# Output projection of an attention block: 64 float32 products, or 192 products of high and low parts

### What is the reference?

```python
weights = jax.nn.softmax(scores / jnp.sqrt(jnp.float32(d_qk)), axis=-1)
attn = jnp.einsum('bhqk,bhkd->bhqd', weights, v)          # 16 heads of 128
out = attn.transpose(0, 2, 1, 3).reshape(B, S, H * D_H) @ W_O.T
...
x = x + out
x = x + 0.5 * _L0_ffn_ref(_layernorm(x, axis=-1), ...)    # 2 shared and 16 routed experts, top 2
```

### What was edited?

The projection is done in three passes with operands that are split in a high and a low part (`o_hi`, `o_lo`, `bb_hi`, `bb_lo`), in 16 chunks: a chunk is one head pair for the four token tiles of one half, 12 products. The first eight chunks are the first half of the tokens. GpSimd splits the weights `bb` ahead of the second expert stage's weights; ScalarE writes each chunk's high part and VectorE its low part, into a ring of six places. The first six chunks are split during the last head pair. All four token tiles of a half accumulate in one PSUM tile and are complete with the half's eighth chunk. `bb` itself now lies in the space of the queries of odd pairs, and the output parts in that of the query weights.

```diff
+NO = 6
+OUT_CHUNKS = [(half, p) for half in range(2) for p in range(NP)]
...
-        qw = sb("qw", [P, NP, 2, 3, P], F32R)
-        bb = sb("bb", [P, NP, D])
+        qw, o_hi, o_lo = shared(
+            "query_weights_or_split_outputs",
+            [("qw", [P, NP, 2, 3, P], F32R)],
+            [("o_hi", [P, NO, HALF], F32R), ("o_lo", [P, NO, HALF], F32R)])
+        bb_hi = sb("bb_hi", [P, NP, D], F32R)
+        bb_lo = sb("bb_lo", [P, NP, D], F32R)
         rzT = sb("rzT", [P, HALF // BT])
...
+            pool.wait_ge(flo_ready, 4)
+            pool.wait_ge(b_used, 2)
+            nc.gpsimd.tensor_copy(bb_hi[:], bb[:]).then_inc(b_split, 1)
+            pool.wait_ge(b_split, 1)
+            nc.gpsimd.tensor_tensor(bb_lo[:], bb[:], bb_hi[:].bitcast(F32), ALU.subtract).then_inc(b_split, 1)
...
-                def out_projection(t):
-                    pe.wait_ge(o_done, 2 * NP - (1 if t < HT else 0))
-                    if t >= 4:
-                        pe.wait_ge(x_attn, t - 3)
-                    for p in range(NP):
-                        ins = nc.tensor.matmul(ps[t % 4 // 2][:, t % 2, 0:D], oT[:, p, t * P:(t + 1) * P], bb[:, p, :],
-                                               start=(p == 0), stop=(p == NP - 1))
+                def out_projection(c):
+                    half, p = OUT_CHUNKS[c]
+                    pe.wait_ge(olo_ready, c + 1)
+                    for b in range(HT):
+                        w = slice(b * P, (b + 1) * P)
+                        ins = three(ps[half][:, b // 2, b % 2 * D:(b % 2 + 1) * D],
+                                    (o_hi[:, c % NO, w], o_lo[:, c % NO, w]), (bb_hi[:, p, :], bb_lo[:, p, :]),
+                                    p == 0 and b % 2 == 0, p == NP - 1)
                     ins.then_inc(proj_o, 1)
-                out_projection(0)
-                for t in range(1, HT + 2):
-                    out_projection(t)
+                pe.wait_ge(b_split, 2)
+                pe.wait_ge(exp_done, NS * NP)
+                for c in range(NP + 5):
+                    out_projection(c)
                 norm_T(2, 0, 2)
-                out_projection(HT + 2)
+                out_projection(NP + 5)
                 norm_T(2, 2, HT)
-                out_projection(HT + 3)
+                out_projection(NP + 6)
+                out_projection(NP + 7)
...
+                    if p == 1 and j == 0:
+                        sc.wait_ge(b_split, 2)
...
+                def out_high(c):
+                    half, p = OUT_CHUNKS[c]
+                    sc.wait_ge(o_done, 2 * p + half + 1)
+                    if c >= NO:
+                        sc.wait_ge(proj_o, c - NO + 1)
+                    if c == 0:
+                        sc.wait_ge(unit_done, 4 * NP)
+                    nc.scalar.copy(o_hi[:, c % NO, :], oT[:, p, half * HALF:(half + 1) * HALF]).then_inc(ohi_ready, 1)
...
+                    if p == NP - 1 and 2 <= s < 2 + NO:
+                        out_high(s - 2)
...
                 take(NP - 1, 1)
-                norm_hi(2, 0)
+                for c in range(NO, NP + 6):
+                    out_high(c)
+                norm_hi(2, 0, 0, 2)
+                out_high(NP + 6)
+                out_high(NP + 7)
+                norm_hi(2, 0, 2, HT)
...
+                def out_low(c):
+                    half, p = OUT_CHUNKS[c]
+                    ve.wait_ge(ohi_ready, c + 1)
+                    nc.vector.tensor_tensor(o_lo[:, c % NO, :], oT[:, p, half * HALF:(half + 1) * HALF],
+                                            o_hi[:, c % NO, :].bitcast(F32), ALU.subtract).then_inc(olo_ready, 1)
...
+                    if p == NP - 1 and 3 <= s < 3 + NO:
+                        out_low(s - 3)
...
                 turn(2 * NP - 1)
+                out_low(6)
                 invert(2 * NP - 1)
+                out_low(7)
                 turn_back(2 * NP - 1)
+                out_low(8)
                 normalise(2 * NP - 1)
+                out_low(9)
+                out_low(10)
                 def residual_attention(t):
-                    ve.wait_ge(proj_o, t + 1)
-                    nc.vector.tensor_tensor(x[:, t, :], ps[t % 4 // 2][:, t % 2, 0:D], x[:, t, :], ALU.add
-                                            ).then_inc(x_attn, 1)
+                    ve.wait_ge(proj_o, (t // HT + 1) * NP)
+                    nc.vector.tensor_tensor(x[:, t, :], ps[t // HT][:, t % HT // 2, t % 2 * D:(t % 2 + 1) * D],
+                                            x[:, t, :], ALU.add).then_inc(x_attn, 1)
                     ve.wait_ge(x_attn, t + 1)
+                for c in range(NP + 3, NP + 5):
+                    out_low(c)
                 statistics(2, range(HT), residual_attention)
+                out_low(NP + 5)
                 normalise_tokens(2, 0)
-                for t in range(HT, NT - 1):
-                    residual_attention(t)
-                    if t > HT:
-                        norm_low(2, 2 * (t - HT - 1), 2 * (t - HT))
-                statistics(2, range(HT, NT), lambda t: residual_attention(t) if t == NT - 1 else None)
+                out_low(NP + 6)
+                norm_low(2, 0, 2)
+                out_low(NP + 7)
+                norm_low(2, 2, HT)
+                statistics(2, range(HT, NT), residual_attention)
                 normalise_tokens(2, 1)
```

More of the change, by code:

```diff
@@ L144, in build @@
         (w_raw, w_hi, w_lo, mm, m_hi, m_lo, lT, g, g_now, r_l, r_e, r_a, r_s1, r_s2, r_m, r_k, r_sum,
-         q_hi, q_lo, qu, qt_) = shared(
+         q_hi, q_lo, qu, qt_, _, bb) = shared(
             "experts_or_queries",
@@ L155, in build @@
             [("q_hi", [P, 2, 2, S], F32R), ("q_lo", [P, 2, 2, S], F32R),
-             ("qu", [P, 4, HALF], F32), ("qt_", [P, 4, HALF], F32)])
+             ("qu", [P, 4, HALF], F32), ("qt_", [P, 4, HALF], F32)],
+            [("before_bb", [P, 2, S], F32), ("bb", [P, NP, D], F32)])
         cos = sb("cos", [P, S])
@@ L217, in build @@
         proj_o, x_attn = sem("proj_o"), sem("x_attn")
+        b_split, ohi_ready, olo_ready = sem("b_split"), sem("ohi_ready"), sem("olo_ready")
         block = ctx.enter_context(nc.Block())
@@ L645, in _, with norm_hi @@
             sc.dma_start(pick[:], pick_in).then_inc(wr_loaded, 16)
-            def norm_hi(l, half):
-                for t in range(half * HT, (half + 1) * HT):
+            def norm_hi(l, half, t0=0, t1=HT):
+                for t in range(half * HT + t0, half * HT + t1):
                     sc.wait_ge(ln[l]["xT_done"], t + 1)
```

### Where does the old version spend its time?

The page is one execution under the profiler, slowest core; times in us unless marked ns, Lnnn a source line. Parts: engine busy times, 40 slices in busy tenths (PEclk is TensorE's granted clock), DMA queues, the critical chain, the costliest instruction groups (busy, mean ns, idle before and its releaser), DMA issues.

```text
span 578.9 us, 8565 instructions
## 1 busy us (share of the span) xinstructions
PE 547.3 (95%) x3084; PEld 395.4 (68%) x3084; DVE 429.2 (74%) x923; ACT 219.6 (38%) x339; POOL 104.3 (18%) x98
## 2 busy tenths in 40 slices
PE   5689999996879999999999999999999988999996
PEld 5478999995655555655555555555568877999995
DVE  7668999888684777676677777676554548899986
ACT  2343444442363334343333334343310334444442
POOL 5554434400220000000000000000042003353410
PEclk9698999999989999999999999999999998999999
DMA  8901111000000000000000000000031001112002
GB/s 275 406 12 45 46 45 36 1 2 1 1 0 2 0 1 1 1 1 1 1 0 1 1 1 1 0 2 1 0 97 50 1 1 36 38 54 54 1 0 75
DMA packets 9249, 18.68 MB, mean 32 GB/s; under 512 B 1280, under 2 KB 3328, under 8 KB 9088
## 3 DMA queue, kind: packets, MB, share of 16 engines
q1 hardware_dynamic: 8928, 18.22, 9.2%
q10 hardware_dynamic: 288, 0.02, 0.0%
HBM read 17.20 MB, written 1.05 MB: 32 GB/s over the span
## 4 chain that ended last, share of the span: by engine, by line
PE 88%; DVE 8%; ACT 2%; issue 1%; DMA 0%; POOL 0%; SPq 0%; DVEq 0%
PE ps L224 20%; PE ps L225 17%; PE ps L226 17%; PE ps L528 13%; PE ps L544 7%; PE ps L621 5%; PE ps L500 3%; DVE x L883 2%; PE ps L503 1%; PE ps L403 1%; PE ps L361 1%; DVE xT_lo L832 1%; PE ps L370 1%; DVE m_lo L889 1%; DVE xn L825 1%
## 5 line engine op out<-in xcount | busy, mean ns | idle before, releaser
L733 ACT ACTIVATE pr<-ps 128x1024 f32<-128x1024 f32 (+1 forms) x96 | 77.9, 811 | 156.5 <-PE ps L226 156.5
L883 DVE SCALAR_TENSOR_TENSOR x<-ps,g_now,x 128x256 f32<-128x256 f32 x256 | 106.0, 475 | 18.7 <-PE ps L226 18.6
L297 POOL TENSOR_TENSOR w_hi<-w_raw,ones 128x512 fp32r<-128x512 f32 x36 | 38.6, 1071 | 394.2 <-DMA w_raw<-in_ffn 262.8
L224 PE MATMUL ps<-w_hi,m_hi 128*128 128x256 f32 x288 | 81.9, 285 | 5.8 <-DVE m_lo L889 5.8
L528 PE MATMUL ps<-pr,vv 128*64 128x512 f32 (+3 forms) x384 | 83.7, 515 | 0.0
L226 PE MATMUL ps<-w_hi,m_lo 128*128 128x256 f32 x288 | 82.0, 285 | 0.0
L225 PE MATMUL ps<-w_lo,m_hi 128*128 128x256 f32 x288 | 81.9, 284 | 0.0
L664 ACT CAST m_hi<-mm 128x512 fp32r<-128x512 f32 x72 | 44.8, 622 | 59.4 <-PE ps L226 59.3
L658 ACT ACTIVATE mm<-ps 128x512 f32<-128x512 f32 x72 | 43.1, 598 | 60.8 <-PE ps L226 58.2
L889 DVE TENSOR_TENSOR m_lo<-mm,m_hi 128x512 fp32r<-128x512 f32 x72 | 63.8, 888 | 0.9
L224 PEld LDWEIGHTS ps<-w_hi,m_hi 128*128 128x128 f32 x288 | 55.6, 193 | 10.0 <-DVE m_lo L889 4.7
(11 more groups left out here) (124 smaller groups left out, 887.8 us busy)
## 6 DMA issues: line engine op xcount, KB each, us to landing
w_raw<-in_ffn SPq DMA_DIRECT2D x36, 256.0 KB, 2.6
wo<-in_wo SPq DMA_DIRECT2D x1, 2048.0 KB, 13.5
x<-in_x SPq DMA_DIRECT2D x8, 128.0 KB, 2.4
out<-x SPq DMA_DIRECT2D x8, 128.0 KB, 1.8
uq<-in_uq SPq DMA_DIRECT2D x1, 512.0 KB, 5.7
uk<-in_uk SPq DMA_DIRECT2D x1, 512.0 KB, 6.5
qr<-in_qr SPq DMA_DIRECT2D x1, 512.0 KB, 7.3
qs<-in_qs SPq DMA_DIRECT2D x1, 512.0 KB, 8.1
```

Source lines behind the costliest of these rows:

```text
L224: nc.tensor.matmul(o, ah, bh, start=start, stop=False, skip_group_check=True)
L733: nc.scalar.activation(pr[:, g % NPB, :, 0:w], ps[g % 2][:, :, 0:w], ACT.Exp, scale=SCALE).then_inc(exp_done, 1)
L883: nc.vector.scalar_tensor_tensor(out=x[:, t, :], in0=unit_out(m, b), scalar=0.5 if j is None else g_now[:, t, j:j + 1], in1=x[:, t, :], op ...
```

### How long did it take before?

| what | value |
|---|---|
| median of 3 runs | 580.5 us |
| the profiled execution | 580.67 us, its span 578.9 us |
| TensorE, matmul | 547.3 us busy (95%), 3,084 instructions |
| VectorE | 429.2 us (74%) |
| ScalarE | 219.6 us (38%) |
| GpSimd | 104.3 us (18%) |
| output projection on TensorE | 128 instructions, 430.4 to 458.8 us; 5% of the chain that ended last |
| granted TensorE clock, mean | 0.979 |

### Did it help?

Change in run time: +1.2%.

The changed kernel takes 587.46 us (median of 4 runs, 586.3 to 588.49) where the kernel before takes 580.26 us: a ratio of 1.0124, with a 95% interval of 1.0093 to 1.0155. It is 7.2 us slower, beyond the range given. The profiled execution has a span of 584.6 us (578.9 before).

A forecast was written before the change was run, and what follows sets the result against it. TensorE was taken to bound the kernel from the last score product to the second expert stage. The terms -5.2 + 1.5 + 2.8 = -0.9 us led from 580.5 to about 579.7 us, range 577.0 to 582.8.

The forecast's parts named there:

- its three terms: Projection and the norm behind it: -5.2 us of TensorE products, +1.5 us wait between transposes, +2.8 us late additions.
- the split of the weights on GpSimd is hidden: Weights' split on GpSimd: claimed to hide because it falls where GpSimd is idle; no time was charged.
- Off TensorE 5.2 us by three passes of short products in place of float32: Projection on TensorE: 192 short products take about 23.0 us instead of 28.2 us, saving 5.2 us.
- An added wait of 1.5 us between the transposes of the second half of the projection: Between first and third token tile's transposes: casts, split parts and subtraction in series against one 1.4 us chunk; 1.5 us wait.
- The splits of the outputs on ScalarE and VectorE mostly hide: Output splits: six pairs fall in the last head pair, later ones each need less than a chunk's 1.4 us.
- 2.8 us back for the four additions that now stand behind the last product: Projection's end, ahead of the norm: four additions with statistics follow the last product instead of one, 2.8 us more.
- The rival: Two new waits bring TensorE clock 0.50, about 1.7 us each; kernel slower at 583 us; no separate chance given.

### Why was the prediction wrong?

The forecast was 579.7 us, 0.9 us faster than the 580.5 us before (its three terms as they stand give 579.6); 587.46 us were measured.

**The main cause.** Two long GpSimd instructions, the cast and the subtraction that split the 128 x 2048 output weights at the start of the attention, hold up VectorE. Its query subtraction, 0.69 us otherwise, took 4.99 us and ended 0.54 us after GpSimd's subtraction of 4.83 us did; TensorE waited 4.93 us for the clipped probabilities behind it. With these two instructions alone added to the kernel before, the time was 587.05 us, 6.6 us more (in its trace 5.2 us up to the projection's first addition, and 1.6 us from a stretch of low clock behind the projection); with the same split cut into sixteen short instructions the changed kernel took 580.93 us, 6.5 us less.

**The step that failed** was that the split of the weights on GpSimd is hidden, as it falls where GpSimd is idle: a term put at nothing, where it cost 5.2 us in a trace and 6.6 us by the medians. I looked at GpSimd's idle time and at when the result is needed (the query cast that waits for it starts at 188 us in the trace before, and the split was done by 174 us), and both were right. What I left out is whom GpSimd's instruction keeps from working. The trace before had a sign of it. VectorE and then GpSimd in the kernel before:

```profile
167.08 0.69 DVE L970 TENSOR_TENSOR qu<-qu,qt__86 64x512 f32<-64x512 f32 x1
...
168.53 0.92 DVE L970 TENSOR_TENSOR qu<-qu,qt__86 64x512 f32<-64x512 f32 x1
```

```profile
167.21 1.03 POOL L349 CAST kf_lo<-kk_lo 64x512 fp32r<-64x512 f32 x1
168.30 0.61 POOL L350 CAST kf_lo<-kk_lo 64x512 fp32r<-64x512 f32 x1
```

The same VectorE addition takes 0.69 us and, where it starts 0.23 us behind a GpSimd cast, 0.92; it ends 0.54 us after the cast does (168.91 to 169.45). The GpSimd cast that starts 0.13 us behind the first addition takes 1.03 instead of 0.61 us. In these rows the second to come waits until the first is nearly through. With a short instruction that costs 0.2 us of VectorE's time; with one of 4.83 us it costs nearly all of it. This is the Trainium skill, "SBUF — State Buffer", section "Who interferes with whom": a VectorE instruction with two SBUF inputs contends with a GpSimd instruction that reads SBUF, and the one that issues first keeps the shared port to its end. This case's traces agree, with 4.99 us against 0.69 us.

**Off TensorE 5.2 us by three passes of short products in place of float32: the rate right, the base a little high.** Products of the new kind start every 0.12 us, as forecast, about 23.0 us in all. The forecast took the 28.2 us for which the float32 products are recorded as busy; by the distance of two of their additions (434.18 to 437.63 us) they took 3.45 us per token tile, 27.6 us, so the products save 4.6 us rather than 5.2.

**An added wait of 1.5 us between the transposes of the second half of the projection: too high.** TensorE waited 0.71 us there. Measured over the whole stretch from the first product to the first addition behind the last chunk, 3.5 us were won; 4.6 less 0.7 makes 3.9, and where the other 0.4 us went is not shown.

**The splits of the outputs on ScalarE and VectorE mostly hide: right.** From the scores of the attention's third step (of its 96) to the projection's first product the changed kernel took 265.3 us; the kernel before with the weights' split alone took 265.1 us without any split of outputs.

**2.8 us back for the four additions that now stand behind the last product: right in kind, a little high.** It was 2.4 us. The sum of the three, as traced, is -1.1 us against a forecast of -0.9, but that nearness has luck in it, as all three terms were too large and their errors cancelled. With the weights' split in pieces and eight more identity products, 580.18 us were measured, 0.9981 of the kernel before (0.9956 to 1.0005): the forecast gain lies inside this interval, and so does none at all. TensorE is done sooner and then waits for VectorE, as forecast: 1.85 us ahead of the last transposes, where it did not wait before.

**The rival, a low clock behind the two new waits at 1.7 us each: right in kind, and treated as unlikely.** Behind the new wait of 0.71 us in the projection the granted clock stayed at 1.00. Behind the waits of 1.85 and 0.69 us that follow it, as TensorE came to one of 0.92 us, the clock fell to 0.50 (1.2 instead of 2.4 GHz) and stayed there from 467.5 to 474.3 us, which cost 2.4 us in the trace. With eight more identity products ahead of those waits the stretch was gone and the time 584.84 us, 2.6 us less; on top of the split in pieces the same products brought 0.75 us. Its true share is open within those two. It is also open how much of it belongs to the change: with the weights' split alone added to the kernel before, so without the wait of 1.85 us, the clock was low from 471.0 to 474.4 us in the same place, which cost 1.6 us. The rival alone would have given 583 us; it did not hold the larger cost.

### What carries over to other kernels?

Before work is put on an idle GpSimd, look at what VectorE does in that stretch: if it has instructions that read two SBUF operands and TensorE hangs on them, keep each GpSimd instruction short. Cutting two 2048-column instructions into eight each made GpSimd's own time longer (10.9 instead of 7.1 us) and took 6.5 us off this kernel. And where partial sums are collected so that several tiles finish together, count the work that waits for the last of them: here it took 2.4 of the 3.5 us won by the cheaper products.

Where a change is worth 1 us and executions of one kernel lie 5 us apart, as here (578.21 to 583.51 us in 25 runs of the kernel before), place the traces at common instructions and read each stretch by itself, and do not take the difference of two medians for the gain.

### What did the runs show that I had not expected?

- The held VectorE instruction ended 0.54 us after GpSimd's did, both behind a cast of 0.61 us and behind a subtraction of 4.83 us, where it takes 0.69 us in all when nothing holds it. So most of its work came after GpSimd's end, however long both had been recorded as busy. A busy engine in a trace can be a waiting one: 4.6 of VectorE's 5.00 busy us in the window from 170 to 175 us were this one held instruction.
- The split in pieces slows VectorE's instructions beside it a little: a clip of 128 x 256 took 0.81 us there where it takes 0.29 us before, without a wait of TensorE.
- The long stall also lengthens the time at low clock: the granted clock was 0.50 from about 170.5 to 180.7 us in the changed kernel and from about 169.4 to 176.2 us in the kernel before. The products behind the stall then ran at the low clock for longer, which is about 1 us of the loss.
- During the projection GpSimd's split of the expert weights and VectorE's low parts also meet: the longest low part took 1.62 us where 0.69 is usual. TensorE did not wait for it, as the ring is filled ahead of it. So VectorE can be held up where it costs 5 us, and where it costs nothing.
